# Norms by sums and ScalarE squares, head means folded into the weights, ranks by accumulators, and a new order at the start, in an audio tower on eight cores

**Profiler page.** One profiled execution on the slowest core, in us unless ns is written; L12 is line 12 of the kernel. 1 busy time (PEld: TensorE's weight loads), 2 busy tenths in 40 slices (PEclk: granted clock), 3 DMA queues, 4 the chain that ended last, 5 costly groups with the idle time before them and its releaser, 6 DMA issues.

```text
span 700.8 us, 14663 instructions; the slowest of 8 cores (691.9 to 700.8 us)
## 1 busy us (share of the span) xinstructions
PE 464.5 (66%) x3707; PEld 275.3 (39%) x3707; DVE 544.8 (78%) x2672; ACT 404.4 (58%) x990; POOL 159.0 (23%) x188
## 2 busy tenths in 40 slices
PE   3578887889755989856798963985354455223245
PEld 1345455645443445544344642533232333112122
DVE  6441323354889999979999999999999999999823
ACT  2246858666993788889376896665483313311112
POOL 5000015330221640412262220470301000101100
PEclk9999789875855999965698995797755555555555
DMA  6000000000000000000000000000000000000000
GB/s 198 23 0 2 2 2 1 2 1 2 1 2 1 2 2 2 3 0 2 1 1 2 3 1 2 0 1 1 1 0 2 0 6 12 0 0 2 1 0 5
DMA packets 1758, 5.18 MB, mean 7 GB/s; under 512 B 162, under 2 KB 1038, under 8 KB 1548
## 3 DMA queue, kind: packets, MB, share of 16 engines
q1 hardware_dynamic: 1676, 4.25, 2.0%
HBM read 3.86 MB, written 0.39 MB: 6 GB/s over the span
## 4 chain that ended last, share of the span: by engine, by line
PE 30%; DVE 26%; issue 20%; ACT 19%; POOL 3%; DMA 1%; DVEq 1%; ACTq 0%; POOLq 0%; SPq 0%
DVE w_s L1956 9%; DVE m L1951 6%; PE ps_s L735 3%; PE ps_s L847 3%; PE ps_y L763 2%; ACT e_s L1352 2%; PE ps_s L744 2%; PE ps_y L864 2%; ACT w_s L1359 2%; ACT w_s L1344 2%; POOL hp L1526 1%; PE ps_vx L1023 1%; ACT w_s L1341 1%; ACT hrg L1290 1%; POOL e_s L1531 1%
## 5 line engine op out<-in xcount | busy, mean ns | idle before, releaser
L1956 DVE MATCH_REPLACE8 w_s<-m,w_s 128x188 f32<-128x188 f32 x672 | 221.7, 341 | 0.2 <-issue 0.2
L1951 DVE MAX8 m<-w_s 128x8 f32<-128x188 f32 x576 | 171.4, 344 | 0.0
L1531 POOL TENSOR_TENSOR e_s<-e_s,w_s 128x564 f32<-128x564 f32 x32 | 44.1, 1379 | 230.3 <-ACT w_s L1359 230.2
L1009 PE MATMUL ps_u<-pack_tok,e_s 128*128 128x128 f32 x64 | 23.9, 374 | 88.2 <-POOL e_s L1531 72.0
L1526 POOL TENSOR_TENSOR hp<-hrg 128x376 f32<-128x376 f32 (+1 forms) x80 | 65.8, 837 | 59.6 <-ACT hrg L1292 53.0
L1254 ACT ACTIVATE e<-ps_s 128x752 f32<-128x752 f32 x64 | 51.2, 801 | 29.4 <-PE ps_y L767 21.3
L847 PE MATMUL ps_s<-hn1T,pack_up 128*128 128x376 f32 (+1 forms) x160 | 62.6, 481 | 6.8 <-ACT hrg L1292 4.4
L1359 ACT ACTIVATE w_s<-w_s,nmax 128x188 f32<-128x188 f32 x96 | 36.6, 448 | 49.6 <-DVE w_s L1956 49.4
L1367 ACT COPY pt<-ps_u 128x380 f32<-128x380 f32 x64 | 30.6, 478 | 44.0 <-PE ps_u L1011 43.4
L1956 DVE MATCH_VALUE_LOAD w_s<-m,w_s 128x8 f32 x672 | 54.7, 81 | 0.4 <-ACT e_s L1352 0.4
L1290 ACT ACTIVATE hrg<-ps_s,pack_down 128x376 f32<-128x376 f32 (+1 forms) x80 | 41.6, 520 | 18.6 <-PE ps_s L848 14.2
(11 more groups left out here) (349 smaller groups left out, 978.1 us busy)
## 6 DMA issues: line engine op xcount, KB each, us to landing
pack_up<-in_up SPq DMA_DIRECT2D x1, 1160.5 KB, 12.5
x_in<-in_x SPq DMA_DIRECT2D x4, 187.5 KB
pack_attn<-in_attn SPq DMA_DIRECT2D x1, 666.5 KB, 9.9
pack_down<-in_down SPq DMA_DIRECT2D x1, 585.5 KB, 13.6
out<-x_in SPq DMA_DIRECT2D x4, 94.0 KB
pack_tok<-in_tok SPq DMA_DIRECT2D x1, 322.0 KB, 4.2
pack_taps<-in_taps SPq DMA_DIRECT2D x1, 275.4 KB
hsum<-in_rows SPq DMA_DIRECT2D x1, 2.5 KB
```

Source lines behind the costliest of these rows:

```text
L1531: pool.tensor_tensor(e_s[:, k], e_s[:, k], w_s[:, k], ALU.subtract).then_inc(*pool_t.step(f"kept{k}"))
L1951: dve.max(m8[:, k, t, :], w_s[:, k, t, :]).then_inc(*dve_t.step(f"k{k}r{r}m{t}"))
L1956: dve.match_replace(w_s[:, k, t, :], m8[:, k, t, :], w_s[:, k, t, :], NEG)\
```

**Timings so far.**

| What | Value |
|---|---|
| time, median of 3 runs | 700.69 us (700.02 to 700.72) |
| profiled execution, its own time | 702.35 us |
| its span, on the slowest core (core 5) | 700.8 us; the cores span 691.9 to 700.8 us |
| busy: TensorE, VectorE, ScalarE, GpSimd | 464.5, 544.8, 404.4, 159.0 us (66%, 78%, 58%, 23%) |
| VectorE in 40 slices, busy tenths | 6441323354889999979999999999999999999823 |
| ScalarE in 40 slices | 2246858666993788889376896665483313311112 |
| TensorE in 40 slices | 3578887889755989856798963985354455223245 |
| granted TensorE clock in 40 slices | 9999789875855999965698995797755555555555 |
| chain that ended last, by engine | PE 30%, DVE 26%, issue 20%, ACT 19%, POOL 3% |

**Task.**

```python
h = tok(x)                                    # dense-tanh chain, then a 15-tap conv with stride 2: 375 -> 188 tokens, D = 64
h = h + attn0(layernorm(h))                   # 32 heads of size 2, causal softmax
h = h + ffn0(layernorm(h))                    # 16 experts, top 2 of them, then a layernorm with gamma and beta
h = h + attn1(layernorm(h))                   # below
h = h + ffn1(layernorm(h))                    # below

def attn1(x):                                 # 8 heads of size 8, k_val = int(188 * 0.3) = 56
    q, k, v = split_heads(x @ qkv_w.T + qkv_b)
    q, k = layernorm(q) * q_gamma + q_beta, layernorm(k) * k_gamma + k_beta   # over the 8 elements of a head
    attn = (q @ k.T) * scale
    keep the k_val largest of each row, softmax over them
    return (attn @ v) @ proj_w.T + proj_b

def ffn1(x):                                  # capacity 0.5: only tokens of the largest router weights are processed
    weights = x @ wr + br
    idx = top_k(weights, 94)[:93]
    y = gelu(x[idx] @ w1 + b1) @ w2 + b2
    return scatter(y * weights[idx]) + x
```

**Patch.** It changes seven things and rewrites the four order strings and `FILLS` to go with them. (1) A layernorm takes a sum (`tensor_reduce`) and the centred values on VectorE; ScalarE squares the centred rows with an accumulator, one row group at a time, and goes on to Ln, Exp and Square. (2) The head means of layer 1's queries and keys go into the weights on the chip: `centred_weights` multiplies them by identity minus the head mean, and the centred bias enters by a matmul with one row. VectorE's bias add, sum, centring and square fall away; ScalarE squares from PSUM. (3) The negation of the row maximum goes from VectorE to ScalarE. (4) The ranks are taken from the accumulators of the comparisons. (5) The bias of the token chain's last product is one matmul ahead of the three. (6) Two small activations on a tile of its own (`spark`) ask for the Tanh and the Ln table ahead of use; constants are split into early and late ones, and some of the clearing goes to GpSimd. (7) Pair 0's keys and rows, which stood outside the order strings, are in them now, and pair 1's token chain is put between and behind them.

```diff
 def centre(src, tag, i, steps, between=None, rows=slice(0, 4)):
-    for n in range(rows.start, rows.stop):
-        last = dve.bn_stats(stats[:, n, :], src[:, n, :])
-    last.then_inc(*steps.step(f"{tag}_st"))
-    fill()
-    dve.wait_ge(*steps.of(f"{tag}_st", i))
-    for n in range(rows.start, rows.stop):
-        last = dve.bn_aggr(mv[:, n, :], stats[:, n, :])
-    last.then_inc(*steps.step(f"{tag}_mv"))
+    dve.tensor_reduce(lnt[:, 0, rows], src[:, rows], AX_X, ALU.add).then_inc(*steps.step(f"{tag}_sum"))
     fill()
-    dve.wait_ge(*steps.of(f"{tag}_mv", i))
-    dve.scalar_tensor_tensor(cen[:, rows], over(mv[:, rows, 0]), -1.0, src[:, rows], ALU.mult, ALU.add)\
+    dve.wait_ge(*steps.of(f"{tag}_sum", i))
+    dve.scalar_tensor_tensor(cen[:, rows], over(lnt[:, 0, rows]), -1.0 / D, src[:, rows], ALU.mult, ALU.add)\
        .then_inc(*steps.step(f"{tag}_cen"))
 def norm_root(tag, n, done, rows):
-    act.wait_ge(*done.of(f"{tag}_mv", n))
-    root(mv[:, rows, 1], lnt[:, 0, rows], lnt[:, 1, rows], tag, n)
+    steps = act_root[tag]
+    act.wait_ge(*done.of(f"{tag}_cen", n))
+    for m in range(rows.start, rows.stop):
+        last = act.activation(squared[:, m, :], cen[:, m, :], ACT.Square, accum_out=lnt[:, 1, m:m + 1])
+    last.then_inc(*steps.step("sum"))
+    act.wait_ge(*steps.of("sum", n))
+    root(lnt[:, 1, rows], lnt[:, 2, rows], lnt[:, 3, rows], tag, n)
...
 def queries_keys1(n):
+    o = chain_bank(n)[0:TP, 0:4 * w].rearrange("p (k t c) -> p k t c", k=2, t=2)
     for t in range(2):
-        o = chain_bank(n)[0:TP, w * t:w * t + w].rearrange("p (k c) -> p k c", k=2)
-        last = pe.matmul(o, hn2T[rows, TP * t:TP * t + TP], w_qkv1[rows, 0:2, rows], start=True, stop=True)
+        pe.matmul(o[:, :, t], ones[BIAS_ROW:BIAS_ROW + 1, 0:TP], centre_row[:, :, 0:w], start=True, stop=False)
+        last = pe.matmul(o[:, :, t], hn2T[rows, TP * t:TP * t + TP], w_qkv1[rows, 0:2, rows], start=False, stop=True)
+def centred_weights(_, part):                      # on PE, with a copy on ACT behind each part
+    if part == 0:
+        for side in range(2):
+            last = pe.transpose(bank(0)[:, P * side:P * side + P], w_qkv1[:, side], ident[:])
+    else:
+        for side in range(2):
+            last = pe.matmul(bank(1)[:, P * side:P * side + P], w_turned[:, P * side:P * side + P], middle[:, 0:P],
+                             start=True, stop=True)
+def squares1(n):                                   # on ACT
+    act.activation(sq[:, :, rows], src, ACT.Square).then_inc(*act_f.step("squares1"))
 def norm_heads(n):
-    for t in range(2):
-        dve.tensor_tensor(dst, src, bias, ALU.add).then_inc(*dve_f.step(("qk1a", "qk1b")[t]))
-    dve.tensor_reduce(sums(0), groups(qk1), AX_X, ALU.add).then_inc(*dve_f.step("g_sum"))
-    dve.scalar_tensor_tensor(groups(c), wide8(0), -1.0 / HD1, groups(qk1), ALU.mult, ALU.add)\
-       .then_inc(*dve_f.step("g_cen"))
-    dve.tensor_tensor(groups(sq), groups(c), groups(c), ALU.mult).then_inc(*dve_f.step("g_sq"))
+    dve.wait_ge(*act_f.of("squares1", n))
     dve.tensor_reduce(sums(2), groups(sq), AX_X, ALU.add).then_inc(*dve_f.step("g_ssq"))
     newton_round(sums(2), sums(3), sums(4), "g", n, dve_f)
-    dve.tensor_tensor(groups(c), groups(c), wide8(3), ALU.mult).then_inc(*dve_f.step("g_norm"))
+    dve.tensor_tensor(groups(c), src, wide8(3), ALU.mult).then_inc(*dve_f.step("g_norm"))
...
 def first_max(i, k):
-    dve.tensor_scalar(nmax[:, k, :], m8[:, k, :, 0], -1.0, None, ALU.mult).then_inc(*dve_s.step(f"m{k}n"))
 def exps1(i, k):
-    act.wait_ge(*dve_s.of(f"m{k}n", i))
+    act.wait_ge(*dve_s.of(f"m{k}t2", i))
+    act.activation(nmax[:, k, :], m8[:, k, :, 0], ACT.Copy, scale=-1.0).then_inc(*act_s.step(f"n{k}"))
...
 def choose(i):
-        dve.tensor_scalar(larger[:, n], others, own, None, ALU.is_gt).then_inc(*dve_c.step(f"ch{2 * n}"))
+        dve.scalar_tensor_tensor(larger[:, n], others, own, all_ones, ALU.is_gt, ALU.mult, accum_out=ahead[:, 0, n:n + 1])
-        dve.scalar_tensor_tensor(equal[:, n], others, own, earlier[:, n // 2], ALU.is_equal, ALU.mult)
+        dve.scalar_tensor_tensor(equal[:, n], others, own, earlier[:, n // 2], ALU.is_equal, ALU.mult, accum_out=ahead[:, 1, n:n + 1])
-    dve.tensor_tensor(larger, larger, equal, ALU.add).then_inc(*dve_c.step("ch8"))
-    dve.tensor_reduce(rank[:], larger, AX_X, ALU.add).then_inc(*dve_c.step("ch9"))
+    dve.tensor_tensor(rank[:], ahead[:, 0], ahead[:, 1], ALU.add).then_inc(*dve_c.step("ch8"))
...
 def first_tok3(i):
+    pe.matmul(o, ones[BIAS_ROW:BIAS_ROW + 1, 0:XT], tok_brow.unsqueeze(1).broadcast_to([1, 3, P]), start=True, stop=False, skip_group_check=True)
     for j in range(3):
-        pe.matmul(o, x3[:, XT * j:XT * j + XT], tok_w[:, 3, :], start=True, stop=False)
-        last = pe.matmul(o, ones[BIAS_ROW:BIAS_ROW + 1, 0:XT], tok_brow, start=False, stop=True)
+        last = pe.matmul(o[:, j], x3[:, XT * j:XT * j + XT], tok_w[:, 3, :], start=False, stop=j == 2, skip_group_check=True)
...
+act.activation(spark[:, 1:2], spark[:, 0:1], ACT.Tanh)      # first instruction of ScalarE
 def first_x4(i):
     act.activation(x4, ps, ACT.Tanh)
+    act.activation(spark[:, 1:2], spark[:, 0:1], ACT.Ln)
...
 ACT, before: all of tok:0 with ra:0, rb:0, v0:0, then tok:1.0 to tok:1.3, then first_keys(); then the order string:
-rows:0.0 tok:1.4 rows:0.2 tok:1.5 rows:0.4 a:0.0 rows:0.6 a:0.1 ra:1 a:0.2 a:0.3 ...
+tok:0.0 tok:0.1 tok:0.2 wc:0.0 tok:0.3 wc:0.1 tok:0.4 tok:0.5 ra:0 tok:0.12 tok:0.13 rb:0 tok:1.0 v0:0 tok:1.1
+keys0:0.0 tok:1.2 keys0:0.1 keys0:0.2 tok:1.3 rows:0.0 rows:0.2 tok:1.4 rows:0.4 a:0.0 rows:0.6 a:0.1 a:0.2 tok:1.5 ...
```

**Predicted.** It took a chain through TensorE, ScalarE and VectorE to bound the kernel until about 175 us, then nearly full VectorE to about 665 us. Terms: 8 + 24 - 2 = 30 us less, so 670 us, range 658 to 684.

**Outcome.** The edit saved 1.8% of the run time.

The kernel after takes 687.83 us (median of 4 runs, 686.91 to 688.25), the kernel before 700.71 us beside it: a ratio of 0.9817, 95% interval 0.9802 to 0.9833. That is 12.9 us less, where 30 were forecast, and above the forecast range. The profiled execution's own time was 686.91 us, its span 685.4 us on core 7 (678.1 to 685.4 us over the cores).

What follows compares the result with a forecast made beforehand.

Steps and rivals of the forecast that it cites:

- the exchange in the norms: Layernorms: VectorE gives up statistics and aggregations for one sum, 7 us over 14 norms; ScalarE takes the squares, 2 us back.
- ScalarE's give-back of 2 us: ScalarE takes on squares and negations; with 12 us in 50 free, only 2 us lost to longer norm chains.
- The 24 us of VectorE: VectorE's nearly full stream from about 175 us: norms, negated maxima, head operations and ranks leave it, moving the end 24 us.
- The start's 8 us: Pair 0's start: keys cast ahead of pair 1's token chain, two table loads and some bias products off the path, 8 us.
- The smaller terms: VectorE's stream: negated maxima about 4 us, head operations of three pairs 7, ranks about 6, the last 1.7 on the tail.
- The forecast rival: Before 175 us ScalarE's accumulating squares delay the scores, VectorE's saved time becomes waits: about 704 us; slower given 0.04.

**Why the prediction was wrong: ScalarE's squares cost 13 us, and VectorE's early time was worth a tenth.**

The prediction held that the change is faster, which is right, by 30 us, which is more than twice the 12.9 us measured. It added 8 us at the start, 24 us of VectorE's work, and took off 2 us for ScalarE. Main cause: the squares with accumulators, put on ScalarE in place of VectorE's statistics, cost 13.3 us. With one plain square for each norm (the sums left out) and all else the same, the kernel takes 674.57 us instead of 687.83.

The term that failed most is the exchange in the norms: 7 us gained on VectorE and 2 us lost on ScalarE, a gain of 5 us. With the old statistics in all norms and the rest of the change kept, the kernel takes 680.33 us: the exchange lost 7.5 us. The rest of the change gained 20.2 us (680.33 against 700.55 us for the kernel before beside it), where 8 and 17 us were forecast. The stretches below are medians of the cores in one profiled execution of each kernel.

- **ScalarE's give-back of 2 us was the term that was mis-sized most.** It was taken from ScalarE's free time in one window (12 us of 50), as if the squares would fall into it. But each of the 80 is an activation and a read of the accumulator, 1.05 us for a norm of four rows on the timeline against 0.41 us for one plain square, and the norm's squares stand between the exponentials that TensorE waits for in ScalarE's order. Against plain squares they cost 7.8 us up to pair 0's first scores, 0.6 us from there to pair 1's, and 4.8 us behind pair 1's. Against the statistics the worst place is ahead of and within pair 0's attention: with the old statistics in the four norms ahead of attention 0 alone (VectorE 3.8 us busier), its first output comes 6.6 us earlier and the kernel takes 681.45 us, 6.4 us less.
- **The granted clock added some 2 us to that, and the kernel before lost it too.** TensorE waited 1.65 us behind pair 1's norm, against 0.49 us with statistics, and on five of eight cores its clock then fell from 2.4 to 1.2 GHz for 3.4 to 6.9 us. With the statistics back, or with one plain square, no core lost the clock there. The five cores end 4.6 us or more behind the three that kept it, but they came to the wait 2.7 to 4.3 us behind them already, as their full clock had begun only at 59.4 to 61.2 us and that of the three at 51.0 to 51.4 us. With one plain square the late cores gain 13.4 us and the early ones 11.2, and the difference of some 2 us is my estimate for the fall behind the wait. In the kernel before TensorE waited 1.70 to 1.80 us at this norm, and six cores lost the clock.
- **The 24 us of VectorE were sized well and counted wrongly.** From the first maximum on, its busy time fell by 23.6 us on the slowest core (27.0 in all). The prediction let all of it move the end, because VectorE was nearly full from 175 us on. But up to pair 1's scores VectorE does not set the pace. From pair 0's first scores to pair 1's it had 8.9 us less to do (125.8 to 116.9 us), and the stretch took 138.5 us after 139.4. Cutting 15.4 us more of pair 0's steps moved the time by 1.5 us (686.36). Other instructions stand between the steps in VectorE's order and wait for TensorE and ScalarE, and when pair 0's steps run out VectorE waits for what comes next: 3.0 us before the change, 11.4 and 3.1 us after it, on the slowest core of each. Behind pair 1's scores it had 14.1 us less to do, but that stretch became only 7.6 us shorter, as the squares cost 4.8 us there; with plain squares it became 12.4 us shorter. Cutting 16.4 us of pair 3's steps moved the time by 12.9 us (674.91). A full engine was taken for the bound of the whole stretch. After the change TensorE and ScalarE were each busy for 90% of the time from 250 to 300 us, so that the chain through them is the likely bound there; no run shows which of the two. The order strings and `FILLS` were rewritten with the change, and what they do to these waits was not measured alone.
- **The start's 8 us rested on the wrong step, and the squares took part of what it gained.** Pair 0's first scores came 5.0 us earlier. The keys were indeed cast 8.3 us earlier, and attention 0 began 5.5 us earlier, but its first output came only 2.5 us earlier. Putting pair 1's token chain ahead of the keys again changed nothing for the worse (685.53 us). TensorE has that token work to do either way and is busy for 83 to 92% of the time from 50 to 100 us, over all cores of both kernels. What does reach the end is what shortens that stretch: with the statistics back in all norms the first output comes 11.0 us before that of the kernel before, and pair 1's scores 13.6 us. Which part of the new start gives this was not taken apart.
- **The smaller terms were near.** The negations, the head means and the ranks left VectorE, 17 us by the forecast. With the norms by statistics, as before, VectorE was busy 14.8 us less than in the kernel before (530.0 against 544.8). The tail behind the last step was 36.9 us before and 36.1 us after, 0.8 us less where 1.7 us were forecast.

The forecast rival, ScalarE paying so much for the squares that VectorE's savings turn into waits, named the right mechanism. It was priced at a loss, about 704 us. The squares took 13.3 us, and the change still gained 12.9.

**What to carry to other kernels.**

Where a full engine does filler work, ask how much filler there is until the next data arrive. If it ran out even briefly before the change, savings ahead of that point may only buy longer waits, and the chain that delivers the data is the bound. One run tells: take work off the engine in that stretch alone and see whether the stretch gets shorter (here 15.4 us of work gave 1.5 us). Price work that moves to another engine by where it stands in that engine's order, not by the idle time of a window: what stands between two instructions that a third engine waits for can be paid in full, and by more if that engine's clock falls behind the wait. Before a difference between cores is put down to one event, look whether they were level when they came to it.

**What the runs showed of the hardware.**

- An activation with an accumulator was followed by a separate read: 248 ns and 192 ns, partly overlapped, some 0.26 us a pair on the timeline. VectorE's comparisons with an accumulator also became two instructions, the read at 79 ns (16 for each of the two comparisons). The Trainium skill, "VectorE: DVE Perf Modes", section "Two Vector instructions with no wait between them", says that an operation that also writes out its accumulator is two instructions; the traces agree for VectorE, and show the same on ScalarE.
- A wait of 1.65 us on TensorE was followed by the half clock on five cores and not on three of the same execution; in the kernel before one of 1.70 to 1.80 us was followed by it on six and not on two. Waits of 0.5 us and of 1.0 us at the same norm were followed by it on none of the eight cores. The eight products took 0.53 us at the full clock and 0.85 us at the half. The Trainium skill, "TensorE: Matmul & The Clock Gate", section "What's actually happening", gives two states, 1.2 and 2.4 GHz; that agrees with these records.
- `max` and `match_replace` over 8 elements instead of 188 took 158 and 149 ns instead of 338 and 334 ns.
